# Attention scores of a graph network: from stacked 96-row products to four 32-row groups

**Profiler page.** The page is one execution under the profiler, slowest core; times in us unless marked ns, Lnnn a source line. Parts: engine busy times, 40 slices in busy tenths (PEclk is TensorE's granted clock), DMA queues, the critical chain, the costliest instruction groups (busy, mean ns, idle before and its releaser), DMA issues.

```text
span 1619.9 us, 26177 instructions
## 1 busy us (share of the span) xinstructions
PE 1366.3 (84%) x8726; PEld 1106.0 (68%) x8726; DVE 1014.3 (63%) x2038; ACT 842.1 (52%) x1393; POOL 667.7 (41%) x552
## 2 busy tenths in 40 slices
PE   3657898988979898897988889798988979898865
PEld 3556767777766867676786768678686867767452
DVE  3242666757666676667666676666766666667635
ACT  1242564646556464556546464654645465564524
POOL 2241535436153544516254362525445162535120
PEclk9978999999989999999999999899999999999877
DMA  4000120404031130403013040301304030220312
GB/s 114 8 29 4 49 70 27 105 27 105 20 77 37 41 91 27 105 23 79 30 46 86 27 105 27 81 26 47 84 27 105 27 96 9 59 46 14 78 37 68
DMA packets 61507, 87.66 MB, mean 54 GB/s; under 512 B 10816, under 2 KB 28352, under 8 KB 61376
## 3 DMA queue, kind: packets, MB, share of 16 engines
q1 hardware_dynamic: 61376, 85.92, 20.5%
HBM read 27.17 MB, written 8.39 MB: 22 GB/s over the span
## 4 chain that ended last, share of the span: by engine, by line
PE 65%; DVE 14%; issue 7%; ACT 7%; POOL 5%; SPq 2%; DMA 0%; DVEq 0%; POOLq 0%; ACTq 0%
PE FB L846 34%; PE BB L846 13%; PE PVb L1022 7%; PE BB L1007 6%; POOL mask L455 3%; DVE attn L796 2%; PE FB L914 2%; DVE E L707 2%; DVE sL L722 1%; DVE zTL L747 1%; PE BB L955 1%; PE FB L882 1%; PE FB L873 1%; DVE xTL L667 1%; POOL x L431 1%
## 5 line engine op out<-in xcount | busy, mean ns | idle before, releaser
L796 DVE TENSOR_TENSOR attn<-BB,adjF 128x1024 f32<-128x1024 f32 x256 | 300.3, 1216 | 28.5 <-PE BB L1007 28.5
L584 ACT ACTIVATE attn<-attn 128x1024 f32<-128x1024 f32 x256 | 262.6, 1053 | 60.7 <-DVE attn L796 54.9
L427 POOL TENSOR_TENSOR rstdB<-vepsB,mhalf 128x2 f32<-128x2 f32 x64 | 44.6, 697 | 540.2 <-DVE nmeanB L659 520.0
L846 PE MATMUL FB<-wH,xTH 128*128 128x256 f32 x512 | 164.1, 321 | 24.3 <-DVE xTL L667 14.4
L1007 PE MATMUL BB<-repC,repP 96*128 96x512 f32 x512 | 167.2, 446 | 18.0 <-DMA repC<-gL 10.0
L1007 PEld LDWEIGHTS BB<-repC,repP 96*128 96x128 f32 x512 | 91.1, 200 | 113.2 <-DVE attn L796 66.1
L846 PE MATMUL FB<-wL,xTH 128*128 128x256 f32 x512 | 157.1, 307 | 0.0
L846 PE MATMUL FB<-wH,xTL 128*128 128x256 f32 x512 | 156.0, 305 | 0.0
L846 PEld LDWEIGHTS FB<-wH,xTH 128*128 128x128 f32 x512 | 111.4, 218 | 51.0 <-DVE xTL L683 27.6
L1022 PE MATMUL PVb<-attn,A 128*32 128x512 f32 x1024 | 139.2, 616 | 5.9 <-ACT attn L584 4.2
L427 POOL TENSOR_TENSOR rstdF<-vepsF,mhalf 128x2 f32<-128x2 f32 x64 | 44.4, 694 | 236.1 <-DVE nmeanF L659 236.1
(11 more groups left out here) (147 smaller groups left out, 3917.9 us busy)
## 6 DMA issues: line engine op xcount, KB each, us to landing
adjN<-in_adj SPq DMA_DIRECT2D x16, 1024.0 KB, 5.3
repP<-XpH SPq DMA_DIRECT2D x128, 128.0 KB, 2.3
repC<-gH SPq DMA_DIRECT2D x128, 128.0 KB, 2.3
x<-in_x SPq DMA_DIRECT2D x16, 512.0 KB, 3.5
repP<-XpL SPq DMA_DIRECT2D x64, 128.0 KB, 2.3
repC<-gL SPq DMA_DIRECT2D x64, 128.0 KB, 2.3
out<-x SPq DMA_DIRECT2D x16, 512.0 KB, 3.2
adjF<-in_L_gnn_W SPq DMA_DIRECT2D x4, 256.0 KB, 3.5
```

The lines of the kernel that those rows point to most:

```text
L427: pool.tensor_tensor(rstd[s][:, half], veps[s][:, half], mhalf[:, half], ALU.pow)\
L584: act.activation(a[:], a[:], ACT.Tanh).then_inc(ev.sem, ev.one(f"S{i}.{j}"))
L796: dve.tensor_tensor(attn[(2 * i + j) % 4][:], BB[:, 2 * j:2 * j + 2, :], adjF[:, m:m + 1, :].broadcast_to([P, 2, N]), ALU.mult)\
L846: last = pe.matmul(dst, a, c, start=(i == 0), stop=(i == n - 1))
```

**Starting point.**

| what | before |
|---|---|
| time, median of 3 runs | 1622.36 us (1620.5 to 1625.07) |
| span of the profiled execution | 1619.9 us |
| granted TensorE clock, mean | 0.935 |
| TensorE matmul busy | 1366.3 us, 84% |
| VectorE busy | 1014.3 us, 63% |
| ScalarE busy | 842.1 us, 52% |
| GpSimd busy | 667.7 us, 41% |
| share of TensorE in the chain of waits | 65% |
| DMA moved | 87.66 MB |

**Reference program.**

```python
Xp = einsum('bnd,hdk->bhnk', X, Wp) + bp[None, :, None, :]     # 8 heads of 32
Xc = einsum('bhnk,hjk->bhnj', Xp, C)
attn = tanh(A[:, None] * einsum('bhnj,bhmj->bhnm', Xc, Xp))    # scores 512 x 512 a head
Xh = einsum('bhnm,bhmk->bhnk', attn, Xp)
x = layernorm(x + relu(concatenate_heads(Xh)))
```

**Patch.** The scores read the projections `XpH`, `XpL`, `XcH`, `XcL` where they lie: four heads of one half `g` in the four 32-row groups of the array, each head into its own PSUM bank, in three accumulating rounds. A step has one signal after all twelve matmuls, and waits for VectorE's reading of both halves of the step before. The copies and `repP`, `repC` are gone, `XcH`, `XcL` and `pvR` have memory of their own, and the heads of a step now are neighbours, so that the last addition on VectorE is one instruction in place of two.

```diff
-        F.s0.1 F.n1.1 B.n4.1 B.Xp1 B.Xc1
+        F.s0.1 F.n1.1 B.n4.1
...
-        repP = sb("repP", [P, H, N], f32r)
-        repC = sb("repC", [P, H, N], f32r)
+        XcH, XcL = sb("XcH", [P, K, N], f32r), sb("XcL", [P, K, N], f32r)
...
-            def spread(rep, slots, h):
-                for s, part in enumerate(slots):
-                    dst = rep[:].rearrange("p (k h) n -> p k h n", k=K)[s * DH:(s + 1) * DH, :, h, :]
-                    sp.dma_start(f32(dst), f32(part[h * DH:(h + 1) * DH])).then_inc(heads_spread[h // 2], 16)
...
-                        dve.wait_ge(B_pe.sem, B_pe.at(f"S{i}.{j}", b))
+                        dve.wait_ge(B_pe.sem, B_pe.at(f"S{i}", b))
...
-                    bank = BB[:, G, :].rearrange("p (t j k) -> p t j k", t=T, j=2)
-                    for g in range(K):
-                        f0 = g * P + G * 2 * DH
-                        rows = x3[:, :, f0:f0 + 2 * DH].rearrange("p t (j d) -> p t j d", j=2)
-                        last = dve.tensor_tensor(rows, bank[:, :, :, g * DH:(g + 1) * DH], rows, ALU.add)
-                    last.then_inc(ev.sem, ev.one(name))
+                    rows = x3[:, :, G * P:(G + 1) * P]
+                    dve.tensor_tensor(rows, BB[:, G, :].rearrange("p (t f) -> p t f", t=T), rows, ALU.add)\
+                        .then_inc(ev.sem, ev.one(name))
...
-                    G, m = divmod(i, T)
-                    for j in range(2):
-                        if i == 0:
-                            who, what = b_reader[("Xc1", "Xn1")[j]]
+                    g, m = divmod(i, T)
+                    if i == 0:
+                        for u in ("Xp0", "Xp1", "Xc0", "Xc1", "Xn0", "Xn1"):
+                            who, what = b_reader[u]
                             pe.wait_ge(who.sem, who.at(what, b))
-                        else:
-                            pe.wait_ge(B_dve.sem, B_dve.at(f"S{i - 1}.{j}", b))
-                        if m == 0 and j == 0:
-                            pe.wait_ge(heads_spread[G], 16 * SPREADS * (b + 1))
-                        for g in range(K):
-                            h = g * HT + 2 * G + j
-                            last = pe.matmul(BB[:, 2 * j + g, :], repP[0:3 * DH, h, m * P:(m + 1) * P], repC[0:3 * DH, h, :],
-                                             start=True, stop=True)
-                        last.then_inc(ev.sem, ev.one(f"S{i}.{j}"))
+                    else:
+                        pe.wait_ge(B_dve.sem, B_dve.at(f"S{i - 1}.1", b))
+                    for a, c in ((XpH, XcH), (XpH, XcL), (XpL, XcH)):
+                        for r in range(HT):
+                            rows = slice(r * DH, (r + 1) * DH)
+                            last = pe.matmul(BB[:, r, :], a[rows, g, m * P:(m + 1) * P], c[rows, g, :],
+                                             start=(a is XpH and c is XcH), stop=(a is XpL))
+                    last.then_inc(ev.sem, ev.one(name))
...
+                    for r in range(HT):
+                        f0 = g * P + r * DH
+                        last = pe.matmul(PV[r * DH:(r + 1) * DH, :], XpN[:, m, f0:f0 + DH],
+                                         attn[(2 * i + r // 2) % 4][:, r % 2, :], start=(m == 0), stop=(m == T - 1))
```

More of the change, by code:

```diff
@@ L140, in build @@
         XpN = A
-        xp_at = nc.sbuf_base
         XpH, XpL = sb("XpH", [P, K, N], f32r), sb("XpL", [P, K, N], f32r)
         gH, gL = sb("gH", [P, T, F], f32r), sb("gL", [P, T, F], f32r)
-        XcH = gH[:].rearrange("p t f -> p (t f)").rearrange("p (k n) -> p k n", k=K)
-        XcL = gL[:].rearrange("p t f -> p (t f)").rearrange("p (k n) -> p k n", k=K)
-        repP = sb("repP", [P, H, N], f32r)
-        repC = sb("repC", [P, H, N], f32r)
+        XcH, XcL = sb("XcH", [P, K, N], f32r), sb("XcL", [P, K, N], f32r)
         attn = [nc.alloc_sbuf_tensor_at(f"attn{i}", [P, 2, N], fp32, offset=zt_at + i * 2 * N * 4) for i in range(2)]
         attn += [sb(f"attn{i}", [P, 2, N]) for i in (2, 3)]
-        pvR = nc.alloc_sbuf_tensor_at("pvR", [P, 2, N], fp32, offset=xp_at)
+        pvR = sb("pvR", [P, 2, N])
         wH, wL = sb("wH", [P, 4, K, F], f32r), sb("wL", [P, 4, K, F], f32r)
@@ L240, in b_pe_signals @@
             k = kind(s_)
-            return [f"{s_}.{j}" for j in range(2)] if k == "S" else [] if k in ("n3", "n4", "af") else [s_]
+            return [] if k in ("n3", "n4", "af") else [s_]
         def b_act_signals(s_):
@@ L272, in build @@
         adj_loaded, x_loaded = sem("adj_loaded"), sem("x_loaded")
-        heads_spread = [sem("heads_spread01"), sem("heads_spread23")]
         out_stored = sem("out_stored")
@@ L279, in build @@
         RAW_LOADS = 1 + 1 + K + 3 + 1 + H
-        SPREADS = 6 * 2
         SETUP_SPLITS = 15
```

**Outcome.** Run time stayed within half a per cent, up by 0.17%.

The changed kernel takes 1624.73 us (median of 19 runs, 1621.78 to 1627.84); the kernel before, measured beside it, 1622.72 us (19 runs). The ratio is 1.0017, 95% interval 1.001 to 1.0024: 2.7 us slower by the ratio (the medians lie 2.0 us apart), where 23 us faster were forecast.

A forecast was written before the change was run, and what follows sets the result against it. The prediction took TensorE to set the pace where the change acts. Its terms, 31 us from score steps less 15 us given back plus 7 us from copies, gave 23 us gain: 1600 us, range 1575 to 1650.

The forecast's parts named there:

- the row groups overlap: Score step on TensorE: four row groups run side by side, three rounds 0.72 us plus some 0.16 us switching, 0.88 us.
- The prediction's 1.1 us by that page: Score step, estimated from the skill's 3.07 times for four row tiles: near 1.1 us, so only 7 us would go.
- The forecast way to slower: Score steps: row groups do not overlap, 2.9 us a step, some 220 us added, 1840 us; chance of slower 0.22.
- 0.24 us times 128 steps: All score steps: each falls from 1.12 to 0.88 us of TensorE's chain, a gain of 31 us.
- the 15 us taken off for the whole program: Deduction from the score-step gain, because VectorE gets scores later and the next step waits for both multiplies.
- The give-back: Between score steps: 0.9 + 2.4 us and handovers, longer than TensorE's 3.3 us between some steps; 15 us taken off.
- the copies: Last graph: nothing hides them, they hold the chain from 1573.6 to 1583.1 us; 7 us of that go.

**Why the prediction was wrong.**

**The main cause.** The change joins the two halves of a score step: VectorE gets nothing until all twelve matmuls are done, and the next step waits until VectorE has read all four banks. In the two last graphs no other work fills TensorE, and there the steps ran in single file: the score stages went from 26.2 and 25.8 us to 32.9 and 31.0 us, 11.9 us in all. At the full granted clock two joined steps take 6.9 us in place of 5.27. A lower clock alone does not explain the loss: in the last graph's score stage the mean clock was 0.82 before and 0.83 after, and the stage still took 5.2 us longer. In the graph before the last one the clock did add to it (0.83 before, 0.74 after). The dropped copies let the same two stages start 8.1 us earlier. The end of the program is thus 3.7 us longer (204.7 to 208.4 us in the traces), the thirteen middle graphs are 0.9 us shorter, and the whole measured 2.7 us slower. (The two traces also differ by 2.6 us ahead of the first score step. Kernels with the changed kernel's code there range from 199.4 to 202.5 us in that stretch, so this is scatter, and the medians are the better measure of the whole.) With the joined step put into the kernel before, alone, the time rose to 1644.3 us; with half steps put back into the two last graphs of the changed kernel alone, it fell to 1615.1 us, under the kernel before by 0.36% (0.23 to 0.49).

**Right: the row groups overlap.** The forecast was three rounds side by side, 0.88 us for a step, and 0.90 to 0.91 us was measured at the full clock. By the full price of about 0.24 us for one matmul, twelve in 0.90 us run 3.2 at a time. The Trainium skill (TensorE: Matmul & The Clock Gate, Part 3) gives 3.07 for four row tiles at 512 columns, and the trace is near it. The prediction's 1.1 us by that page had 0.16 us of switching on top, which the step itself does not show. The forecast way to slower, row groups in series at 1840 us, did not happen.

**Wrong: 0.24 us times 128 steps.** The forecast took 0.24 us off each of the 128 score steps, 31 us. This is the step that failed first. The 1.12 us that it started from was read from one place, a step between a PV step and products, and applied to all; and even there step and products together went only from 2.55 to 2.53 us. A graph has eight steps: the first two lie beside VectorE's multiply and splits, whose length did not change (3.67 us before, 3.66 after); the fifth is followed by products that wait for another chain, and saved nothing; between two runs of full-array products a step had held TensorE for 0.93 us only. Behind a row-group step the next product stage is longer by 0.09 to 0.12 us. Together a middle graph saved 0.47 us where 1.9 were summed, and the 15 us taken off for the whole program, which no row gives, were too few. Of the 6 us that 0.47 makes in thirteen graphs the middle kept 0.9: some 4 went to slow products (below), and the stretch from a graph's first transposes to its first score step took 2.8 us longer (54.3 to 57.1 us in all), for a reason that was not tried; later stages gave about as much back. The Trainium skill (TensorEngine Tiling (Array Packing), Key Properties) says that a change of tiling mode drains the array; the 0.09 to 0.12 us are in line with that, but no run shows that the drain is their cause.

**Wrong: no price for the joining at the end.** The give-back was priced for middle graphs alone, as a period of 3.3 us against 3.3. The last graph was read in the chain of waits for the copies only, although the same view goes on to its steps: before, each pair took 5.27 us with ScalarE and PV in the chain, and nothing covered a longer handshake. At 3.4 us a step sixteen steps lose some 13 us, and 11.9 us were measured; it is the largest term, and the sum had it at nothing.

**Mis-sized: the copies.** 7 us were forecast; with the copies made for the first graph alone, the kernel before took 1611.0 us, 10.7 us less, nearly all of it at the end.

**Not foreseen: the clock.** The joined wait leaves TensorE idle beside VectorE's multiply: the second score step starts 3.9 us after the first where it started 2.9 us after it before (means of 14 graphs). In three of 14 graphs the granted clock then fell to its lower level, and the 24 products behind took 4.0 to 4.6 us instead of 3.06, about 4 us together. The joining is enough for this, without any freed time: with the steps of the kernel before joined and nothing else changed, 4 of 14 graphs had slow products, and with its copies dropped alone none. Freed time adds to it. With two of the three rounds left out, a step fell to 0.44 us, yet the kernel took 1611.8 us: 13 of 14 graphs had the slow products. With TensorE kept busy in the gap by matmuls on constant data (fillers) the same kernel took 1572.1 us; some 22 of those 39 us lie in the score stages with these products, and 18 in the attention layer's first products, which were slow in most graphs of the kernel before as well. For the changed kernel itself fillers removed the slow products but not the time (1626.9 us), because the clock fell in another stretch of the graph instead; so the clock is shown to take back a larger saving in score time, and is not shown to be what made this change slower.

**What to carry to other kernels.**

A saving per step is worth what its neighbours leave of it: sum it over the places of the step, each with the stage behind it, and not from one row times the count. When a change widens a step, look at what the step hands over and how late, and price that where the pipeline drains and nothing else fills the engine: sixteen uncovered steps outweighed 112 covered ones. And where a wait or freed time becomes idle time of TensorE, look at the granted clock behind it before calling it a gain.

**What the runs showed of the hardware.**

Twelve 32-row matmuls of 512 columns in four row groups took 0.90 us at the full granted clock, four 0.44 us; at the lower level the twelve took 1.68 us in the last graphs, where they take 1.00 us at the full one. Added work made a kernel faster by 39 us (the changed one with two thirds of the score matmuls left out): in the graph shown, nine constant matmuls kept the granted clock at 1.00 across a gap in which TensorE had been busy for 0.82 of 3.00 us and now was for 2.32, and the 24 products behind took 3.0 us in place of 5.2. Why they also kept the clock up for products later in the graph is not shown. Some 50 MB of copies inside the core's memory, over the whole run, cost the middle graphs nothing that can be seen (1215.3 us with them, 1214.7 without).
